# A three-layer graph convolution with a routed feed-forward: surplus matmuls and gathered units earlier in layers two and three, wider spacing of the tile epilogues, and the partition maximum on TensorE and VectorE

### What is the reference?

```python
def _gcn_conv(x, W, b, src, dst, norm, num_nodes):   # norm = dinv[src] * dinv[dst], self loops added
    h = x @ W
    msg = h[src] * norm[:, None]
    agg = jax.ops.segment_sum(msg, dst, num_segments=num_nodes)
    return agg + b

h = relu(_gcn_conv(layernorm(x), W1, b1, ...))
h = relu(_gcn_conv(h, W2, b2, ...))
x = x + _gcn_conv(h, W3, b3, ...)

# second part, on layernorm(x): a router picks 3124 of 6250 rows
weights = xn @ wr + br
_, idx = top_k(weights, 3125); sel_idx = idx[:3124]
y = (gelu(xn[sel_idx] @ w1 + b1) @ w2 + b2) * weights[sel_idx]
x = x + zeros.at[sel_idx].set(y) + xn
```

### What was edited?

The surplus matmul of layers two and three moves from unit 150 of the layer to unit 85, that of layer one from the end of the first tile to 38 units after it; the places that hang on it (`OVER_AT`, and through it the first `SUM_AT`) move along. Gathered units begin at unit 200 in all layers (before, at 300 in layers two and three) and end where they did. The places at which consecutive tiles are closed are at least 20 units apart instead of 15. The maximum over the partitions that sets the scale of layer three's rows is no longer GpSimd's `partition_all_reduce`, which stood between the surplus and the gathers of layer two, but a transpose, a VectorE reduction and a matmul with ones that spreads it. The last four tiles of layer three keep their normalized rows in buffers of their own, so they do not wait for the stores of the group before.

```diff
@@ -140,7 +140,7 @@
 ROUNDS = [(27, 15), (23, 15), (19, 15), (15, 15), (11, 15), (7, 15), (3, 15), (0, 7)]
 
 
-SPARSE_FROM = (4 * TILES + 4, 300, 300)
+SPARSE_FROM = (4 * TILES + 4, 4 * TILES + 4, 4 * TILES + 4)
 SPARSE_TO = [n * TILES - 30 for n in DENSE]
 PAUSE = (9, 5, 5)
 
@@ -171,7 +171,7 @@
 UNITS = len(UNIT)
 START = [min(u for u, (p, i) in enumerate(UNIT) if p == q) for q in range(len(Q))]
 END = [max(u for u, (p, i) in enumerate(UNIT) if p == q) + 1 for q in range(len(Q))]
-SPILL_AT = [END[0], START[TILES] + 150, START[2 * TILES] + 150]
+SPILL_AT = [END[0] + 38, START[TILES] + 85, START[2 * TILES] + 85]
 OVER_AT = [SPILL_AT[0] + 45, SPILL_AT[1] + 50, SPILL_AT[2] + 50]
 
 
@@ -179,7 +179,7 @@
     out = []
     for q in range(len(Q)):
         u = max(END[q], OVER_AT[q // TILES] + 14)
-        out.append(max(u, out[-1] + 15) if q % TILES else u)
+        out.append(max(u, out[-1] + 20) if q % TILES else u)
     return out
 
 
@@ -273,6 +273,7 @@
 SETTLED_OF = [max(b + 1 for b, cs in enumerate(BATCHES) if cs[0] < CHD and cs[0] <= min(2 * j + 1, DSTEPS - 1) // P) if j < SCAN else 0
               for j in range(NPAIR)]
 MEASURE_AT = PROD_AT[TILES - 1] + 1
+PEAK_TURN_AT, PEAK_SPREAD_AT = MEASURE_AT + 90, MEASURE_AT + 110
 SLOT_OF = ((DENSE[0] - 1) % 3, 3, DENSE[0] % 3, (DENSE[0] + 1) % 3)
 assert TD == DENSE[0] + 2
 FETCHED = [(l, Q[q]) for l in (1, 2) for q in DENSE_Q if q // TILES == l]
@@ -300,7 +301,7 @@
 assert all(STEP_TILE[g] == STEP_TILE[a] + g - a for a, b in SPOT_GROUPS for g in range(a, b))
 SPOTS = by_unit([STEP_UNIT[a] - 60 for a, b in SPOT_GROUPS])
 NORM_SPACE = 6
-XN_FROM = [0] * (len(NORMS) - 1) + [NORMS[-2]]
+assert NORMS[-2:] == (3, 1)
 NORM_TILE = [(g, i) for g, n in enumerate(NORMS) for i in range(n)]
 NORM_TILE_AT = [NORM_AT[g] + NORM_SPACE * (i + 1) if g < len(NORMS) - 1 else NORM_AT[g] for g, i in NORM_TILE]
 NORM_TILES_OF = by_unit(NORM_TILE_AT)
@@ -503,6 +504,13 @@
     u_sb = area_w[:, 2 * D:4 * D].rearrange("p (i d) -> p i d", i=2)
     fresh = area_w[:, 4 * D:6 * D].rearrange("p (i f n) -> p i f n", i=2, f=HALVES)
     x_again = area_w[:, 4 * D:6 * D].rearrange("p (i d) -> p i d", i=2)
+    xn_more = sb("xn_more", [P, D])
+    last_sum = 3 * TILES - 1
+
+    def xn_of(g, i):
+        if g == len(NORMS) - 1:
+            return x_again[:, 1 - last_sum % 2]
+        return (u_sb[:, 0], u_sb[:, 1], xn_more[:])[i] if g == len(NORMS) - 2 else xn[:, i]
 
     nodes = area_b.rearrange("p (t d) -> p t d", t=TILES)
     hh = [a.bitcast(F16).rearrange("p (t d) -> p t d", t=TILES) for a in (area_a, area_b, area_a)]
@@ -568,7 +576,7 @@
     assert at + (SLOTS - FIRST_SLOTS - late_a) * 2 * D <= TILES * D
     rows = [area[:, a + i * 2 * D:a + (i + 1) * 2 * D] for area, a, i in spaces]
     out_sum = area_w[:, 0:2 * D].rearrange("p (i d) -> p i d", i=2)
-    product = area_w[:, 2 * D:3 * D]
+    product = x_again[:, last_sum % 2]
     tri, tile16, token, bits = sb("tri", [P, P]), sb("tile16", [P, TILES], F16), sb("token", [P, TILES], I32), sb("bits", [P, 15])
     trial_masks = sb("trial_masks", [P, len(ROUNDS), 16], I32)
     list_i, gate, chosen = sb("list_i", [P, SLOTS], I32), sb("gate", [P, SLOTS]), sb("chosen", [P, TILES])
@@ -648,6 +656,7 @@
     degrees = ag[1][:, 300:300 + TILES]
     extra_degrees = ag[0][:, 400:401]
     first_bank = [both[:, 0:D], ag[2][:, 0:D]]
+    peak_row, peak_spread = both[:, 0:P], both[:, D:D + 1]
     choice_count, choice_ties = both[:, 0:15], both[:, 64:64 + 4 * TILES]
     listed = [both[:, 320:320 + 2 * n] for n in CHOICE_SLOTS]
     turned = [pw[1][:, 1, 0:D] if s in BLOCKS[0] or s % 2 == 0 else ag[1][:, 0:D] for s in range(SLOTS)]
@@ -923,7 +932,9 @@
                 done(dve.tensor_reduce(peaks, hh[1][:, :, 0:D], AX.X, ALU.max, apply_absolute_value=True))
                 dve.tensor_reduce(small[:, 18:19], peaks, AX.X, ALU.max).then_inc(m_v, 1)
                 dve.wait_ge(m_p, 1)
-                done(dve.tensor_scalar(small[:, 19:20], small[:, 19:20], small[:, 13:14], 1.001, ALU.mult, ALU.mult))
+                done(dve.tensor_reduce(small[0:1, 20:21], peak_row[0:1], AX.X, ALU.max), "peak")
+                dve.wait_ge(m_p, 2)
+                done(dve.tensor_scalar(small[:, 19:20], peak_spread, small[:, 13:14], 1.001, ALU.mult, ALU.mult))
                 done(dve.tensor_scalar(small[:, 19:20], small[:, 19:20], small[:, 6:7], small[:, 4:5], ALU.add, ALU.mult))
                 scales(2, small[:, 19:20])
                 factors(2)
@@ -964,9 +975,9 @@
                 (g, i), t = NORM_TILE[k], Q[2 * TILES + k]
                 if i == 0 and 0 < g <= EARLY_GROUPS:
                     dve.wait_ge(pairs_out, 48 * NORM_FROM[g])
-                elif i == 0 and g and not XN_FROM[g]:
-                    dve.wait_ge(pairs_late, 48 * (NORM_FROM[g] - EARLY))
-                to = xn[:, XN_FROM[g] + i]
+                elif i == 0 and g == EARLY_GROUPS + 1:
+                    dve.wait_ge(turned_s, 2 * TILES)
+                to = xn_of(g, i)
                 chained(dve.tensor_scalar(to, nodes[:, t], aggr[:, g % 2, i, 0:1], rstd_x[:, g % 2, i:i + 1], ALU.subtract, ALU.mult))
                 dve.tensor_tensor(nodes[:, t], nodes[:, t], to, ALU.add).then_inc(norm_s, 1)
                 dve.scalar_tensor_tensor(x_junk, to, 1.0, wr_b, ALU.mult, ALU.mult, accum_out=route[:, t:t + 1]).then_inc(stat_s, 1)
@@ -1379,6 +1390,12 @@
                         listing(0)
                     for s in ROWS_TURNS.get(at["u"], ()):
                         turn(s)
+                    if at["u"] == PEAK_TURN_AT:
+                        pe.wait_ge(m_v, 1)
+                        pe.transpose(peak_row[0:1, :], small[:, 18:19], ident[:]).then_inc(m_p, 1)
+                    if at["u"] == PEAK_SPREAD_AT:
+                        pe.wait_ge(c_dve, steps["peak"])
+                        pe.matmul(peak_spread, ones[0:1, :], small[0:1, 20:21], start=True, stop=True, skip_group_check=True).then_inc(m_p, 1)
                     unit(at["u"])
                     at["u"] += 1
                     if at["u"] in SPILL_AT:
@@ -1889,9 +1906,6 @@
                 pool.tensor_scalar(trial_masks[:, r, 0:tests], bits[:, 0:tests], float(1 << low_bit), None, ALU.mult).then_inc(s_c, 1)
             for l in range(1, 3):
                 spill(l)
-                if l == 1:
-                    pool.wait_ge(m_v, 1)
-                    pool.partition_all_reduce(small[:, 19:20], small[:, 18:19], P, RED.max).then_inc(m_p, 1)
                 for g in range(LAYER_STEP[l], LAYER_STEP[l + 1]):
                     fetch_row(g)
 
@@ -2025,7 +2039,7 @@
                     t = Q[2 * TILES + NORM_FROM[g] + i]
                     m = P if t < TILES - 1 else LAST
                     sp.wait_ge(norm_s, NORM_FROM[g] + i + 1)
-                    sp.dma_start(pair_dram[t * P:t * P + P, 0:D], xn[:, XN_FROM[g] + i]).then_inc(stored, 16)
+                    sp.dma_start(pair_dram[t * P:t * P + P, 0:D], xn_of(g, i)).then_inc(stored, 16)
                     sp.dma_start(pair_dram[t * P:t * P + P, D:2 * D], nodes[:, t]).then_inc(stored, 16)
                     sp.dma_start(out[t * P:t * P + m, :], nodes[0:m, t]).then_inc(stored, 16)
```

### What did one profiled run look like?

How to read it: one execution, slowest core, us unless ns; L and a number is a source line. 1 busy time by engine, 2 the same in 40 slices (tenths; PEclk the granted TensorE clock), 3 DMA queues, 4 the chain that set the end, 5 groups by cost and what they waited for, 6 DMA issues and landing times.

```text
span 2338.1 us, 28885 instructions
## 1 busy us (share of the span) xinstructions
PE 1956.6 (84%) x10168; PEld 1095.6 (47%) x10168; DVE 1060.9 (45%) x3269; ACT 525.5 (22%) x1127; POOL 1138.6 (49%) x1213
## 2 busy tenths in 40 slices
PE   6775688779878878898988788898998989888998
PEld 5562455445444445553434344444443434344666
DVE  7668786557444444542211111111254435574622
ACT  5614233233333334430111111111000000002110
POOL 4302835446544546523566666662366666661221
PEclk9865898889979979999999999899999999999999
DMA  6557233334443435465555555554577677854110
GB/s 238 169 189 246 78 108 128 125 125 144 155 139 129 161 127 171 155 235 184 191 183 199 186 195 197 192 197 148 186 278 268 230 254 263 283 195 146 40 41 26
DMA packets 170452, 403.41 MB, mean 173 GB/s; under 512 B 29419, under 2 KB 122529, under 8 KB 157640
## 3 DMA queue, kind: packets, MB, share of 16 engines
q1 hardware_dynamic: 119720, 263.44, 31.9%
q0 software_dynamic: 50592, 138.13, 19.1%
HBM read 282.57 MB, written 118.89 MB: 172 GB/s over the span
## 4 chain that ended last, share of the span: by engine, by line
PE 58%; another core or an unknown queue 15%; issue 10%; DVE 7%; ACT 4%; POOL 3%; DMA 1%; SPq 1%; POOLq 0%; DVEq 0%; ACTq 0%
PE ag L1255 20%; PE pw L1255 12%; PE ag L1267 6%; PE pw L1222 5%; PE pw L1351 2%; ACT space_ring L1593 2%; PE ag L1364 2%; PE pw L1283 2%; PE pw L1364 2%; PE both L1283 1%; PE ag L1351 1%; PE both L1275 1%; POOL space_rows L1818 1%; POOL space_rows L1856 1%
## 5 line engine op out<-in xcount | busy, mean ns | idle before, releaser
L1856 POOL DMA_INDIRECT space_rows<-row_dram,src_s x947 | 939.1, 992 | 470.8 <-issue 220.8
L1255 PE MATMUL ag<-space_a,space_ring 128*128 128x512 f16 x2107 | 663.2, 397 | 15.2 <-POOL space_ring L1864 11.1
L1222 PE MATMUL pw<-space_tables 128*128 128x147 f16 (+1 forms) x2022 | 343.6, 255 | 142.9 <-ACT space_ring L1593 67.1
L1222 PEld LDWEIGHTS pw<-space_tables 128*128 128x128 f16 x2022 | 222.9, 118 | 355.3 <-ACT space_ring L1593 83.7
L1267 PE MATMUL ag<-space_rows,hots 128*128 128x512 f16 x947 | 368.9, 390 | 2.1 <-issue 2.0
L1593 ACT ACTIVATE space_ring<-pw 128x784 f16<-128x784 f32 (+1 forms) x257 | 218.9, 857 | 409.2 <-PE pw L1222 307.2
L878 DVE TENSOR_TENSOR space_tables<-iota_two,space_tables 128x294 f16<-128x294 f16 (+1 forms) x1011 | 300.4, 329 | 0.0
L875 DVE TENSOR_TENSOR space_tables<-iota_many,space_tables 128x512 f16<-128x512 f16 x506 | 212.7, 420 | 157.6 <-PE pw L1222 123.0
L1255 PEld LDWEIGHTS ag<-space_a,space_ring 128*128 128x128 f16 x2107 | 206.1, 101 | 123.0 <-issue 22.7
L1255 PE MATMUL pw<-space_b,space_ring 128*128 128x512 f16 x735 | 201.6, 394 | 0.0
L1255 PE MATMUL pw<-space_a,space_ring 128*128 128x512 f16 x686 | 173.6, 386 | 2.7 <-issue 2.7
(11 more groups left out here) (409 smaller groups left out, 2051.3 us busy)
## 6 DMA issues: line engine op xcount, KB each, us to landing
space_ring<-adj SPq DMA_DIRECT2D x48, 1568.0 KB
adj<-space_ring SPq DMA_DIRECT2D x34, 1568.0 KB
space_tables<-adj SPq DMA_DIRECT2D x17, 1568.0 KB
extra<-hots SPq DMA_DIRECT2D x3, 6272.0 KB, 23.2
space_work<-extra SPq DMA_DIRECT2D x147, 128.0 KB
space_rows<-row_dram,src_s POOLq DMA_INDIRECT x947
space_b<-in_x_turned SPq DMA_DIRECT2D x7, 896.0 KB, 12.4
space_a<-in_x SPq DMA_DIRECT2D x7, 896.0 KB
```

What stands on the lines that cost most here:

```text
L1222: pe.matmul(pw[v % 2][:, half, at_c:at_c + n], olo[:, j % RING // 2, :, j % 2 * 2 + i], ohi[:, j % RING, 0:n, i], start=s == FIRST[w], sto ...
L1255: mm = pe.matmul(bank(q), a[:, k, :], hh[l][:, k, :], start=i == 0 and not own, stop=i == TILES - 1)
L1856: pool.indirect_dma_start(slots[g % GR], None, row_dram[STEP_LAYER[g]], bass.IndirectOffsetOnAxis(src_s[:, s:s + 1], 0)).then_inc(g_in[g % ...
```

### How long did it take before?

| | us |
|---|---|
| time, median of 3 runs (lowest to highest) | 2340.63 (2334.24 to 2351.36) |
| the profiled execution, its own time | 2339.84 |
| span of its profile | 2338.1 |
| TensorE (PE) busy | 1956.6 (84%) |
| GpSimd (POOL) busy | 1138.6 (49%) |
| VectorE (DVE) busy | 1060.9 (45%) |
| ScalarE (ACT) busy | 525.5 (22%) |
| mean granted TensorE clock | 0.914 |

### What was predicted before the run?

TensorE was taken to set the pace, so only its idle time could go: 12 + 20 + 5 + 6 = 43 us, discounted to 39, giving 2302 us, range 2272 to 2332.

### Did it help?

The edit saved 2.8% of the run time.

The changed kernel takes 2281.05 us (median of 10 runs, 2263.73 to 2296.03), the kernel before beside it 2348.42 us (10 runs): ratio 0.9716, 95% interval 0.9682 to 0.9749, faster by 2.8%, or 67 us. The profiled executions are 2338.1 and 2285.2 us long, 52.9 us apart; their work is the same (TensorE 10168 and 10171 matmuls, 403.41 MB moved by both).

The account below looks back on a forecast made before the run.

Parts of the forecast that it names:

- Only TensorE's idle time can go: Where the change acts: TensorE sets the pace with as many matmuls as before; 78 us idle in 500 us of layer two.
- The spacing in layer one, 12 us: Layer one: 20 units give transposes six units of slack, about 0.4 us each; a third of 37.2 us returns, 12 us.
- The waits in layer two are worst in the backlog that begins with the first sum; it moves 65 units earlier, so fewer tiles queue: Layer two: earlier first sum shortens the queue, wider spacing gives extra rows time; 20 of 78 us, layer three about 5.
- as forecast (14): GpSimd, layer two: of the surplus's 16.86 us wait for its matmul, 65 units earlier give back 14, off the path.
- Earlier gathers are off the path, since the gathers keep up: GpSimd, layer two: gathers start earlier and the reduction's 6.31 us idle goes, but this is off the path.
- Idle time stands before transposes and products because their places come too early: Layer two: nearly all idle time precedes tile-closing transposes and products, placed too early for their chain; none before gathered matmuls.
- The tail, 6 us: Tail: TensorE waits 14.5 us for VectorE, which waits for stores; own places for rows give back about 6 us.
- Layer one's later surplus, 0 to 5 us lost: Layer one: the later surplus matmul only moves its 9.6 us wait, GpSimd's work comes later; 0, at worst 5 lost.
- The rival: Layer one: later surplus delays the first sum, VectorE stands behind it, waits merely shift; 2350 us; chance of slower 0.05.

### Why was the prediction right, and where it was not?

**The outcome.** Forecast were 2302 us (2272 to 2332) and a gain of 39 us; measured were 2281.05 us and 67 us, ratio 0.9716 (0.9682 to 0.9749). Direction and range held, the gain was too small by 28 us. In part this was luck: a step that was counted with up to 20 us in layer two gave nothing by itself, and one that was counted with nothing gave about 24.

**The main cause.** The gain is the sum of two parts that hardly disturb each other. One is that the gathered matmuls of layers two and three (those whose rows GpSimd fetches) begin at unit 200 of the layer instead of 300 (a unit is one matmul of the layer's fixed order), with the surplus matmul early enough for it (unit 85 instead of 150): alone these two give a ratio of 0.984 (0.9746 to 0.9929), the whole change without the wider spacing 0.983 (0.9764 to 0.990). The other is the spacing of 20 instead of 15 units between the closings of tiles (sum, transpose, product): alone 0.990 (0.9858 to 0.9942). By the medians the first is the larger, but the intervals overlap. The product of the two, 0.984 x 0.990 = 0.974, is the measured ratio within its interval. What they remove is TensorE's idle time and time at half clock in the layers, not work: in layers two and three what is left without the idle time and without half of the time at half clock is 464 and 431 us before, 469 and 432 after.

**"Only TensorE's idle time can go": right.** Its busy time in layer two went from 499.9 to 496.6 us, its idle time from 81.7 to 59.6. Its time at half clock fell too, from 71.7 to 54.6, for which the prediction had no term.

**The spacing in layer one, 12 us: right in mechanism, too small.** At 15 units the transpose stood one unit behind the product whose rows it needs; all 37.2 us of this wait lay at tiles 15 or 16 units apart. With 20 units alone the wait was 8.9 us, and layer one took 781 us in the trace, 18 less than with only the own places of the last rows changed, on the same chip. The whole change kept 19.0 us of the wait.

**"The waits in layer two are worst in the backlog that begins with the first sum; it moves 65 units earlier, so fewer tiles queue", with the wider spacing 20 us in layer two and 5 in layer three: wrong.** This step failed. The trace of the kernel before already spoke against it: of 79.5 us of waits of transposes and products in layer two only 9.6 stand in the backlog, the first tiles, which wait to be closed until the surplus is summed. With the surplus matmuls alone moved to unit 85, and the first sums with them, the kernel took 2331.24 us, ratio 1.0025 (1.0003 to 1.0047). The surplus did wait 13.9 us less in the whole change, as forecast (14), but by itself its earlier place only makes GpSimd fill its 16 slots sooner and wait longer for TensorE (32.59 us before the 17th gather instead of 17.76).

**"Earlier gathers are off the path, since the gathers keep up": half right, and the term that was mis-sized, 0 instead of about 1%.** With the gathered units alone from unit 200 the ratio was 0.990 (0.986 to 0.9936), 24 us that the sum did not have. Yet the gathers do keep up: with each of the 617 gathers of layers two and three slower by 0.10 us, 62 us in all, the two layers grew by 4.9 us in the traces (whole kernel 2305.75 us, ratio 0.979, 0.9674 to 0.9901). So it is where the gathered matmuls stand among the dense ones, or what moves with them, that counts, and not the speed of the gathers. The earlier surplus does have a use beside it: with the gathered units alone moved, TensorE waited 4.8 and 3.1 us for the first gathers of layers two and three, with both moved it did not.

**"Idle time stands before transposes and products because their places come too early": only partly.** In layer two of the kernel before, 3.9 us of waits stood ahead of transposes of tiles closed up to 16 units behind the one before (3.4 of them at the layer's first tile) and 43.2 us ahead of those over 22 units behind it. The wider spacing left the latter as they were (50.4 us alone, 40.9 in the whole change); it took the waits of products from 32.4 to 16.9 us. In the one long wait that was followed up, the times at which the other engines were released say that TensorE was still multiplying, at 0.36 us a matmul instead of 0.22, ahead of 6.8 us at half clock.

**The tail, 6 us: wrong.** Own places for the last normalized rows shortened the longest wait before the first transposes of chosen rows from 10.7 to 6.9 us, but alone the kernel stayed where it was, ratio 0.9997 (0.9961 to 1.0032).

**Layer one's later surplus, 0 to 5 us lost: right by the times.** Its wait stayed about the same (9.6 us before, 11.4 after), and with this surplus put back in the changed kernel the ratio was 0.9733 (0.9705 to 0.9761) against 0.9716. The rival, that it would stall VectorE and make the kernel slower at 2350 us, did not come. One trace beside two others on the same chip shows layer one 18 us longer with it, so a small price stays possible.

**What stays open.** Why the layers spend less time idle and at half clock when the gathered matmuls are spread over 1338 instead of 1238 dense ones in layer two (1436 instead of 1336 in layer three) was not shown. No run changed the mix of matmuls with everything else held: an earlier first gathered unit also moves the ends of the gathered tiles, and so the distances between closings (in layer three 18 pairs of tiles are then 15 or 16 units apart instead of 12, and 2 instead of 10 are 17 to 30 apart). This rival, that the new places of the closings and not the mix give the gain, was not tested. Nor was the clock itself varied, or the reduction taken off GpSimd by itself; what is left for it beside the other parts is within their intervals.

### What carries over to other kernels?

Idle time that a profile puts before an instruction may have arisen earlier: compare the rows of TensorE with the times at which other engines are released by its matmuls before a dependency is blamed. Where two streams of work share an engine, spreading the second one over more of the first can be worth as much as removing waits at the seams (here 1.0% each), and starting its supply earlier was worth nothing until its use started earlier too (ratio 1.0025). Before a queue is blamed, count how much of the idle time lies in it (here 9.6 of 79.5 us). Where two dependent steps of an in-order engine stand at fixed places, a few more units between them can pay at once (15 to 20 units: 1.0%).

### What did the runs show of the hardware that was not expected?

TensorE seems to run not only at two paces in this kernel. Dense matmuls of 512 columns stand 0.216 us apart in its rows at full clock, and 0.43 us apart at half; by the release of GpSimd's slots four of them take 1.43 us, 0.36 us each, in the stretch ahead of a half-clock one, while the granted clock is given as 1.00. The Trainium skill, page "TensorE: Matmul & The Clock Gate", section "Wait — 56ns, not 53.3ns?", has 215.7 ns and 426.7 ns for the two levels, which this case's rows agree with. The same page of the Trainium skill says in "What's actually happening" that the gate's ratio has only two values and that intermediate durations are matmuls at half clock with overhead. The recorded clock of these traces has two values as well (0.5 and 1.00), but the pace in between goes with a recorded clock of 1.00, so on the durations the measurement stands against it, as far as the recorded clock can be trusted for that stretch. No run shows what slows the matmuls there. The releases show that pace in four places of layer two before, in seven after and in three to seven in the other traces (three or more in a row, 1.35 to 1.5 us apart).

One layer of identical code took 820.1, 816.9, 813.8, 799.3 and 798.1 us in five traces, more apart than most parts of this change are worth. The pairs from one chip and one session agree better (799.3 and 798.1; 816.9 and 813.8), and on one and the same chip the kernel before had a median of 2323.53 us in one session and 2354.08 in another. So only the ratios of repeated runs beside each other could tell the parts apart.
